# Products of scores and values on four 64x64 tiles of TensorE, with half of the heads' token halves swapped in PSUM

## The edit

For odd h, the `Y` rows of the two token halves are swapped: half `a` of head group h lies in partitions of half (a + h) mod 2. The matmuls of `values` go through pairs of h, then g, then the four combinations of half and h of the pair, so that four successive matmuls have the four combinations of row half and column half of TensorE's array. The matmuls of `from_state` go through g, then a, then h. VectorE's division becomes three instructions: even h on 128 partitions, and odd h in two of 64 partitions each, whose output partitions are the swapped ones.

```diff
--- before.py
+++ after.py
@@ -190,6 +190,12 @@
 
             c = n % 4
             return slice(c * P + a * HALF, c * P + (a + 1) * HALF), slice(a * HALF, (a + 1) * HALF)
+
+        def valued(a, h):
+
+
+            b = (a + h) % 2
+            return slice(b * HALF, (b + 1) * HALF)
 
         block = ctx.enter_context(nc.Block())
 
@@ -311,14 +317,14 @@
                 pe.wait_ge(s_mid, n + 1)
                 if not first:
                     pe.wait_ge(s_state, state_count(n - 1))
-                for a in range(1 if first else 0, 2):
-                    cols, out = tokens(n, a)
-                    held = mid if a else state[:, n % 2, :]
-                    for g in range(4):
+                for g in range(4):
+                    for a in range(1 if first else 0, 2):
+                        cols = tokens(n, a)[0]
+                        held = mid if a else state[:, n % 2, :]
                         for h in range(4):
                             rows = slice(32 * h, 32 * h + 32)
-                            mm = matmul(Y[out, h, g * W:(g + 1) * W], src[rows, g, cols], held[rows, g * W:(g + 1) * W],
-                                        g == 0, False)
+                            mm = matmul(Y[valued(a, h), h, g * W:(g + 1) * W], src[rows, g, cols],
+                                        held[rows, g * W:(g + 1) * W], g == 0, False)
                             if a == 1 and g == 3:
                                 mm.then_inc(s_score, 1)
 
@@ -330,12 +336,12 @@
                     pe.wait_ge(s_sel, n + 1)
                 pe.wait_ge(s_v, n + 1)
                 pe.wait_ge(s_one, 2)
-                for h in range(4):
+                for h in (0, 2):
                     for g in range(4):
-                        for a in range(2):
+                        for a, i in ((0, h), (1, h), (0, h + 1), (1, h + 1)):
                             rows = tokens(n, a)[1]
-                            mm = matmul(Y[rows, h, g * W:(g + 1) * W], sm[rows, h, g, :], v[rows, c, 4 * g + h, :],
-                                        first and a == 0 and g == 0, True)
+                            mm = matmul(Y[valued(a, i), i, g * W:(g + 1) * W], sm[rows, i, g, :],
+                                        v[rows, c, 4 * g + i, :], first and a == 0 and g == 0, True)
                 mm.then_inc(s_av, 1)
 
             def t_y(n):
@@ -646,8 +652,15 @@
                 elif n:
                     dve.wait_ge(s_yl, n)
                     dve.wait_ge(s_yh, n)
-                e.tensor_tensor(y[:, :].rearrange("p (h g i) -> p h g i", h=4, g=4), out[:, :, :, 0:32],
-                                inv.broadcast_to([P, 4, 4, 32]), ALU.mult).then_inc(s_y, 1)
+                dst = y[:, :].rearrange("p (h g i) -> p h g i", h=4, g=4)
+                e.tensor_tensor(dst[:, 0:4:2, :, :], out[:, 0:4:2, :, 0:32],
+                                inv[:, 0:4:2, :, :].broadcast_to([P, 2, 4, 32]), ALU.mult)
+                for a in range(2):
+
+                    at, to = valued(a, 1), tokens(n, a)[1]
+                    made = e.tensor_tensor(dst[to, 1:4:2, :, :], out[at, 1:4:2, :, 0:32],
+                                           inv[at, 1:4:2, :, :].broadcast_to([HALF, 2, 4, 32]), ALU.mult)
+                made.then_inc(s_y, 1)
 
             def t_y(n):
                 dve.wait_ge(s_yth, n - NT + 5)
```

## The computation

```python
q = elu(q) + 1; k = elu(k) + 1
def step(carry, inp):
    kv, ksum = carry
    qt, kt, vt = inp
    kv = kv + kt[..., :, None] * vt[..., None, :]
    ksum = ksum + kt
    num = jnp.einsum('bhi,bhij->bhj', qt, kv)
    den = jnp.einsum('bhi,bhi->bh', qt, ksum)[..., None] + EPS
    return ((kv, ksum), num / den)
```

## The kernel as it stood

| what | value |
|---|---|
| median of 3 executions | 1075.11 us (1074.18 to 1104.5) |
| the profiled execution | 1077.97 us |
| its span | 1076.2 us |
| TensorE (PE) matmuls busy | 1048.8 us, 97% |
| TensorE weight loads (PEld) busy | 616.9 us, 57% |
| VectorE (DVE) busy | 648.9 us, 60% |
| ScalarE (ACT) busy | 458.3 us, 43% |
| GpSimd (POOL) busy | 534.8 us, 50% |
| chain that ended last | PE 93%, DVE 2%, the rest 1% or less each |
| granted TensorE clock, mean | 0.99 |

### One profiled run, no edit

The page is one execution under the profiler, slowest core; times in us unless marked ns, Lnnn a source line. Parts: engine busy times, 40 slices in busy tenths (PEclk is TensorE's granted clock), DMA queues, the critical chain, the costliest instruction groups (busy, mean ns, idle before and its releaser), DMA issues.

```text
span 1076.2 us, 43457 instructions
## 1 busy us (share of the span) xinstructions
PE 1048.8 (97%) x19504; PEld 616.9 (57%) x19504; DVE 648.9 (60%) x1319; ACT 458.3 (43%) x715; POOL 534.8 (50%) x524
## 2 busy tenths in 40 slices
PE   5989999999999999999999999999999999999996
PEld 3456555556556556556555555555555655655663
DVE  6666666666666566565665656566565656644454
ACT  5633452533534353452534444353452534434222
POOL 3445665554554454554455454455455455443233
PEclk9989999999999999999999999999999999999997
DMA  8615333333324324224333234333323433221121
GB/s 270 92 34 84 80 66 81 81 73 79 75 71 81 75 66 91 71 66 86 75 78 79 70 70 83 75 76 81 70 72 84 71 81 76 61 61 46 32 58 45
DMA packets 185354, 82.51 MB, mean 77 GB/s; under 512 B 165840, under 2 KB 165840, under 8 KB 185168
## 3 DMA queue, kind: packets, MB, share of 16 engines
q1 hardware_dynamic: 185168, 79.73, 33.5%
HBM read 22.81 MB, written 16.78 MB: 37 GB/s over the span
## 4 chain that ended last, share of the span: by engine, by line
PE 93%; DVE 2%; POOL 1%; ACT 1%; issue 1%; DMA 1%; POOLq 0%
PE R L212 70%; PE S L212 21%; PE R L216 3%; POOL st L838 1%; DVE st L578 0%; POOL xn L840 0%; DMA x2t<-x2b 0%; DVE xs L661 0%; DVE sm L618 0%; POOL xnhl L853 0%; DMA xs<-in_L_attn_x 0%; DVE wl L716 0%; DVE raw L755 0%; ACT qk L426 0%; ACT wh L417 0%
## 5 line engine op out<-in xcount | busy, mean ns | idle before, releaser
L212 PE MATMUL R<-xt,wh 128*128 128x512 f16 x1024 | 307.1, 382 | 2.4 <-ACT wh L417 2.4
L601 DVE SCALAR_TENSOR_TENSOR qk<-qk,rel 128x512 f32<-128x512 f32 x128 | 131.1, 1025 | 170.1 <-ACT rel L429 170.0
L872 POOL TENSOR_TENSOR yhl<-y,yhl 128x512 f16<-128x512 f32 x60 | 70.1, 1168 | 322.0 <-ACT yhl L417 322.0
L212 PE MATMUL R<-xt,wl 128*128 128x512 f16 x512 | 194.3, 381 | 0.0
L838 POOL TENSOR_TENSOR st<-st,half 128x1 f32<-128x1 f32 x128 | 94.1, 735 | 187.8 <-DVE st L583 175.3
L212 PE MATMUL R<-wh,xt 128*128 128x512 f16 x512 | 161.5, 382 | 0.0
L212 PEld LDWEIGHTS R<-xt,wh 128*128 128x128 f16 x1024 | 96.9, 98 | 108.7 <-DVE xt L709 2.6
L426 ACT ACTIVATE qk<-R,bqk,wm 128x512 f32<-128x512 f32 x128 | 99.5, 777 | 121.4 <-PE R L212 121.3
L212 PEld LDWEIGHTS S<-v,sm 64*64 64x64 f32 x4096 | 124.5, 135 | 28.6 <-issue 25.4
L212 PE MATMUL R<-wph,yt 128*128 128x512 f16 x512 | 132.9, 382 | 2.0 <-DVE yt L654 2.0
L212 PE MATMUL S<-v,sm 64*64 64x33 f32 x4096 | 131.6, 221 | 2.3 <-DVE sm L618 2.3
(11 more groups left out here) (90 smaller groups left out, 1440.7 us busy)
## 6 DMA issues: line engine op xcount, KB each, us to landing
xs<-in_L_attn_x SPq DMA_DIRECT2D x64, 256.0 KB, 3.4
out<-xs SPq DMA_DIRECT2D x64, 256.0 KB, 2.5
raw<-in_L_attn_W_attn SPq DMA_DIRECT2D x3, 1024.0 KB, 9.3
xs<-in_L_attn_W_proj SPq DMA_DIRECT2D x4, 256.0 KB
raw<-in_L_ffn_weight SPq DMA_DIRECT2D x1, 1024.0 KB, 16.4
x2t<-x2b SPq DMA_TRANSPOSE x62, 2.4
xt<-xnhl SPq DMA_TRANSPOSE x60, 3.2
yt<-yhl SPq DMA_TRANSPOSE x60, 3.3
```

The lines of the kernel that those rows point to most:

```text
L212: return e.matmul(out, a, b, start=start, stop=stop, skip_group_check=True)
L601: e.scalar_tensor_tensor(qk[j % 2][:, i, :], qk[j % 2][:, i, :], 1.0, rel[:, (u - 1) % 2, :], ALU.min, ALU.add).then_inc(s_phi, 1)
L872: e.tensor_tensor(yhl[:, n % 2, 1, :], y[:, :], yhl[:, n % 2, 0, :], ALU.subtract).then_inc(s_yl, 1)
```

## A guess before measuring

The prediction took TensorE, busy for all of a 16.30 us step, to bound the kernel. From 1075 us it took 63 for the values and 6 for the state products, and added 2 for the last steps: 1008 us, range 990 to 1032.

## Measured

Run time went down by 4.8%.

The changed kernel takes 1022.28 us (median of four, 1022.13 to 1024.29), the kernel before beside it 1074.64 us: a ratio of 0.952, with a 95% interval of 0.950 to 0.954, or 52.4 us. One of the four executions of the kernel before was a slow one, 1104.5 us, and the ratio leaves it out. The profiled execution took 1024.29 us, its span is 1022.6 us (1076.2 us before), and the granted TensorE clock is 0.99 in both.

A forecast was written before the change was run, and what follows sets the result against it.

The forecast's parts named there:

- The values' products: Values' stretch of each step: four tiles in turn at 62 ns per tile take 0.99 us, not 1.98, saving 63 us.
- The state products: Scores and state products, 1.62 us a step: the new order brings perhaps 0.1 us a step, 6 us.
- The longer division: VectorE's division: three instructions take 1.26 us, 0.57 us more, hidden by 2.9 us of slack before the scores.
- the 2 us in the last steps: End of the kernel: little work is left to hide the longer division, so 2 us are lost.
- as long as the others keep up: Whole kernel: shortening TensorE's row of work shortens the kernel on this condition; VectorE's load becomes 10.7 us of a 15.2 us step.
- The 16.30 us that the prediction called a step: One step of the kernel before: TensorE is busy for all of 16.30 us at full clock, VectorE has 10.15 us.
- The strongest rival: Values and division: tiles sharing a half don't run together, values stay 1.98 us, division comes onto the path: 1111 us; slower, 0.03.

## Looking back

### Why the prediction came near, and what it missed

**Main cause.** The kernel gains 52.4 us because the values' products, 64x64 tiles of TensorE's array, now come in turn to four tiles instead of two. Their stretch fell from 1.98 to 1.07 us a step, 58.8 us in 64 steps. This was shown by keeping the swapped places and changing the order of the values' products alone: with one change of tile pair in a step the values took 1.79 us (kernel 1057.59 us), with three changes 1.39 us (1036.83 us), with the four tiles in turn 1.07 us (1022.28 us). The products at work show it too: 9 in a window of 50 ns amid the stretch in the kernel before (500.20 to 500.25), 19 in the changed one (494.05 to 494.10), with 221 ns for one in both.

**The values' products.** The prediction took 62 ns per product and tile from the kernel before, and divided by four tiles: 0.99 us a step, 63 us saved. Measured were 1.07 us, 16.7 ns a product, and 58.8 us saved. That a tile keeps its rate with four in turn was an estimate, which no row of the kernel before shows; the runs show it. The records don't name the tile, but by their spacing rounds of two products start 58.3 ns apart in the kernel before, and rounds of four 58.3 ns apart in the changed one, from the second round on. So the step held, 4 us too large, as the rest of the stretch, for its first products and for the turn to the update, came once a step in both kernels, with 0.12 us and 0.13 us. 32 rounds and 0.12 us are 1.98 us, 16 rounds and 0.13 us are 1.07; the prediction halved the 0.12 us too.

**The state products.** It said 0.1 us a step, 6 us. Alternating the token halves brought 0.112 us a step in the mean, 7.2 us, and 0.15 us in a step that nothing disturbs; with their old order put back the kernel took 1030.74 us, 8.5 us more.

**The longer division.** It said that 0.57 us more for each division hides in 2.9 us of slack. The three instructions took 1.27 us in place of 0.69, as sized, and hid in every step but the first: with one division instruction, which leaves the odd heads' halves swapped in the result, the kernel took 1022.50 us, no less. Of the 2 us in the last steps about 1 came, and not from the division. From the start of the values of four steps before the end to the end of the span, the kernel before takes 61.4 us and the changed one 57.2, 4.2 less, where five shorter stretches of values and four of scores and state would give about 5; with one division instruction it is 57.3 us. In the first step the wait for `y` grew by 1.5 us, from 2.9 to 4.4: 0.9 are the values' saving, which this wait takes back, and 0.6 the longer division, as with one instruction it is 3.8.

**What failed: "as long as the others keep up", with the slack checked for VectorE's division alone.** The predicted 1008 us were 14 us too low (the range of 990 to 1032 held it), and 10.3 us of these are a new wait for a DMA the prediction didn't look at. The last layer needs x2 transposed. ScalarE rounds it just before the values, SyncE issues the transpose at about their start, and values, update and output projection hide the transfer. The 0.92 us saved lie in exactly that stretch. From the issue to the time at which TensorE could start the last layer (the output projection's start plus its 2.60 us), the median fell from 4.61 to 4.13 us. It fell by half of the 0.92 us, as the issue moved forward too, from 0.67 to 0.23 us behind the start of the values in the median; but where SyncE was held by the other transpose, which waits for VectorE, the issue came up to 0.84 us behind it, and 3.50 us were left. The landing times of this transpose, changed kernel:

```profile
DMA to landing us min/median/max: 2.3/3.8/4.5
```

So in 18 of 57 full steps the transfer landed later than that time, by 7.7 us in all; in the kernel before in none of them, and once in the last steps, by 0.4 us. TensorE started about 0.13 us after a late landing, so it was held in 22 steps, and that makes the 10.3 us. Issuing this transpose ahead of the other one brought 7.0 us back (1015.27 us), and did nothing for the kernel before (1076.89 us against 1074.6). Part of the slow landings is left, and 0.05 us a step of the wait with it. The slack was there to be read: in the kernel before, one such transpose was issued at 484.39, landed after 4.4 us, at 488.8, and the last layer started at 488.98.

The rest is in the terms: 4 us less from the values and 1.5 us in the first step, against 1 us more from the state products and 1 us that the last steps didn't lose. That adds up to 13.8 of the 14.3 us. The 16.30 us that the prediction called a step is a window a little longer than one, whose mean is 16.10 us; its sum doesn't rest on it.

**The strongest rival** said that tiles which share a row half or a column half don't run together, so that the values stay at 1.98 us and the division comes onto the path: 1111 us. Both halves of it fell, the first at 1.07 us, the second as the kernel with one division instruction took 1022.50 us against 1022.28.

### What to carry to other kernels

Where small matmuls alternate between two tiles of the array, try putting half of the outputs in the other column half, so that all four have work in turn (here the stretch fell from 1.98 to 1.07 us), and pay the rearrangement on an engine with slack (here 0.58 us of VectorE a step). Then check every transfer that is hidden under the shortened stretch, not only the engines: compare its slowest landing, not its median (here 4.4 us, not 2.4), with the distance from issue to use in the trace of the kernel before (here 4.59 us, from 484.39 to 488.98).

### What the runs showed of the hardware

- A 64x64 tile started a float32 product of 33 columns, one of the 64 records of a step, every 58.3 ns, with two tiles in turn (kernel before) and with four (changed kernel); the products of one round started 7 ns apart.
- TensorE overlapped the work of the two pairs of tiles across a change of pair when the products came head by head: three changes of tile pair in a step saved 0.59 us and one 0.20 us. At a change the first products of the free pair started ahead of the last three rounds of the busy pair, six products that stand earlier in the program, and both pairs then kept their 58 ns. The records don't name the tile, so this is read from their spacing; that starts leave the program's order is shown by name where scores end and state products begin, as in the program all scores come first (changed kernel):

```profile
483.99 0.85 PE L218 MATMUL S<-qk 32*64 32x64 f32 x60
484.62 0.21 PE L218 MATMUL S<-state,qk 32*64 32x33 f32 x1
484.63 0.25 PE L218 MATMUL S<-qk 32*64 32x64 f32 x3
484.67 0.22 PE L218 MATMUL S<-state,qk 32*64 32x33 f32 x1
484.68 0.22 PE L218 MATMUL S<-qk 32*64 32x64 f32 x1
```

- The same transpose of 128x512 bf16 landed in 2.3 to 2.6 us or in 3.4 to 4.5 us, with few between and one at 5.1. Without the first and the last of each kernel, over 3 us took 21 of 60 in the kernel before, 37 of 60 in the changed one, and 29 of 60 with the transpose issued first, whose view ends as follows:

```profile
DMA to landing us min/median/max: 2.3/2.6/5.1
```

What decides which of the two it is stays open: slow and fast landings were seen with the same distances to the DMAs issued before and after. In the kernel before, the one issued at 275.43 landed in 3.96 us, 1.32 us behind the issue before it and 1.28 us ahead of the next; the one at 291.59 landed in 2.44 us, at 1.33 and 1.29 us.
